# Attention layer of a graph network: row sums one per spread, and four of them behind the exchange of the scores

## What was changed

Before, the first 12 row sums of a group came two by two behind the spreads 11 to 16, and the exchange of the scores came behind the last spread. Now one row sum comes behind each of the spreads 10 to 17, then the exchange of the scores, then the four row sums that are left of the twelve. The wait for the previous group's sum to be merged moves from the spread 11 to the spread 10.

```diff
-                    if k >= 11:
-                        if k == 11 and m:
-                            pe.wait_ge(S3["merged"], s)
-                        for q in range(2):
-                            if now and scores:
-                                sum_rows(s, done, j, now.pop(0), scores, largest)
+                    if k == 10 and m:
+                        pe.wait_ge(S3["merged"], s)
+                    if k >= 10 and scores:
+                        sum_rows(s, done, j, now.pop(0), scores, largest)
+                if scores:
+                    exchange_scores(done3)
                 while now:
                     sum_rows(s, done, j, now.pop(0), scores, largest)
-                if scores:
-                    exchange_scores(done3)
```

## The program it belongs to

```python
feats = jnp.einsum('nf,hfo->hno', x, W)
z = s_self[:, edge_row] + s_neigh[:, edge_col]
e = jnp.where(z > 0, z, LEAKY_ALPHA * z) * adj_val[None, :]

def seg_softmax(e_h):
    m = jax.ops.segment_max(e_h, edge_row, num_segments=N)
    ex = jnp.exp(e_h - m[edge_row])
    s = jax.ops.segment_sum(ex, edge_row, num_segments=N)
    return ex / s[edge_row]
...
def aggregate(alpha_h, feat_h):
    return jax.ops.segment_sum(alpha_h[:, None] * feat_h[edge_col], edge_row, num_segments=N)
```

## The kernel as it stood

| what | before |
|---|---|
| median of 3 runs | 3588.75 us (3584.76 to 3601.11) |
| profiled execution: time | 3595.47 us |
| profiled execution: span in the trace | 3593.7 us |
| TensorE busy | 2676.3 us (74%) |
| VectorE busy | 2399.1 us (67%) |
| ScalarE busy | 1261.2 us (35%) |
| GpSimd busy | 2590.6 us (72%) |

### Profiler output for the unedited kernel

How to read it: one execution, slowest core, us unless ns; L and a number is a source line. 1 busy time by engine, 2 the same in 40 slices (tenths; PEclk the granted TensorE clock), 3 DMA queues, 4 the chain that set the end, 5 groups by cost and what they waited for, 6 DMA issues and landing times. The chain is left out here.

```text
span 3593.7 us, 57632 instructions
## 1 busy us (share of the span) xinstructions
PE 2676.3 (74%) x15797; PEld 2096.4 (58%) x15797; DVE 2399.1 (67%) x6562; ACT 1261.2 (35%) x4439; POOL 2590.6 (72%) x2719
## 2 busy tenths in 40 slices
PE   5578888888887856777666766647888888888887
PEld 3366666666666634555555555535666666666665
DVE  5578778787787833333333333327989998899987
ACT  4211111111111111111111111115777777777775
POOL 7777777777777747777777777747777777777771
PEclk8799999999999978888888888867999998899988
DMA  4344444444444425555555555534444444444441
GB/s 121 109 112 119 118 116 117 118 119 118 116 117 118 119 78 139 138 137 136 138 137 140 137 139 137 134 82 111 116 115 117 118 118 112 111 118 116 117 115 40
DMA packets 280884, 425.09 MB, mean 118 GB/s; under 512 B 116420, under 2 KB 198994, under 8 KB 280658
## 3 DMA queue, kind: packets, MB, share of 16 engines
q0 software_dynamic: 126560, 337.39, 36.2%
q1 hardware_dynamic: 108146, 52.91, 5.6%
q10 hardware_dynamic: 46080, 33.84, 2.9%
HBM read 372.96 MB, written 50.94 MB: 118 GB/s over the span
## 5 line engine op out<-in xcount | busy, mean ns | idle before, releaser
L799 POOL DMA_INDIRECT big<-msg,idx x1664 | 1580.0, 950 | 543.3 <-issue 489.9
L1095 PE MATMUL bank<-big,OH 128*128 128x257 f32 x3328 | 962.4, 435 | 291.2 <-DMA big<-msg,idx 291.2
L1285 POOL DMA_INDIRECT big<-msg,gidx x882 | 835.2, 947 | 341.1 <-issue 266.9
L1095 PEld LDWEIGHTS bank<-big,OH 128*128 128x128 f32 x3328 | 688.9, 217 | 422.5 <-DMA big<-msg,idx 301.0
L1408 DVE TENSOR_REDUCE cmax<-bank 128x4 f32<-128x512 f32 x882 | 604.6, 689 | 92.8 <-PE bank L1739 87.9
L1665 ACT ACTIVATE big<-big,pr 128x64 f32<-128x64 f32 x2684 | 651.2, 342 | 0.0
L1752 PE MATMUL bank<-big,OH 128*128 128x260 f32 x1764 | 587.6, 447 | 10.3 <-DVE big L1571 5.6
L1739 PE MATMUL bank<-mixedT,sel 108*128 108x128 bf16 x3528 | 371.0, 235 | 93.3 <-DVE cmax L1408 47.2
L1739 PEld LDWEIGHTS bank<-mixedT,sel 108*128 108x128 bf16 x3528 | 279.2, 105 | 229.1 <-DVE cmax L1408 84.7
L1752 PEld LDWEIGHTS bank<-big,OH 128*128 128x128 f32 x1764 | 330.1, 216 | 41.3 <-ACT big L1665 12.4
L1125 PEld LDWEIGHTS bank<-OH 128*98 128x98 f32 x1664 | 185.8, 167 | 147.0 <-DVE OH L962 87.1
(11 more groups left out here) (266 smaller groups left out, 3748.3 us busy)
## 6 DMA issues: line engine op xcount, KB each, us to landing
big<-msg,idx POOLq DMA_INDIRECT x1664
big<-msg,gidx POOLq DMA_INDIRECT x882
msg<-y ACTq DMA_DIRECT2D x64, 130.0 KB
msg<-y ACTq DMA_DIRECT2D x64, 128.0 KB
root<-y ACTq DMA_DIRECT2D x64, 128.0 KB
root<-root SPq DMA_DIRECT2D x64, 128.0 KB
xw<-in_x SPq DMA_DIRECT2D x64, 128.0 KB
x<-x1n ACTq DMA_DIRECT2D x64, 128.0 KB
```

The costliest lines, as they stand in the source:

```text
L799: pool.indirect_dma_start(out=G[:, j, k, 0:D], out_offset=None, in_=msg[0:NODES, :], in_offset=bass.IndirectOffsetOnAxis(ap=idx[:, j, k:k ...
L1095: ins = pe.matmul(pagg[j][:, 0:D + 1], OH[:, j, k, :], G[:, j, k, 0:D + 1], start=(k == 0), stop=False)
L1285: pool.indirect_dma_start(out=G[:, j, k, 0:D + HEADS], out_offset=None, in_=msg3[0:NODES, :], in_offset=bass.IndirectOffsetOnAxis(ap=gidx[ ...
```

## Measured

The edit saved 0.99% of the run time.

The changed kernel takes 3555.59 us (median of 4 runs, 3553.74 to 3558.75), beside 3589.77 us before in the same comparison: ratio 0.9901, 95% interval 0.9876 to 0.9926, about 34 us. The profiled executions differ by 36.7 us (spans 3593.7 and 3557.0 us).

What follows compares the result with a forecast made beforehand. GpSimd's busy and issue time was taken to bound steps at 22.3 to 22.5 us, down from 23.3: about 0.9 us in 48 steps, 43 us, perhaps a few more from the draining ring. Predicted 3545 us, range 3522 to 3578.

Steps and rivals of the forecast that it cites:

- VectorE is paced by two sums per spread: Step's tail: two row sums behind a spread take 1.10 us, its maximum starts only after them; VectorE waits 1.8 us a step.
- The bound of 0.55 + 0.2 us for a slot with one sum: TensorE's time per spread slot with one row sum, claimed to be below VectorE's 0.69 us maximum.
- GpSimd takes the gain back at about 22.3 us a step: Gathers: GpSimd's busy time plus issue, 574/25.7 = 22.3 us a step, limits steps to 22.3 to 22.5 us, not 21.5.
- The size: 0.9 us a step and 43 us forecast: Attention steps: about 0.9 us less in each of 48 steps, 43 us or 1.2% in all.
- GpSimd's slack before: Gathers before the change: the only slack was 24.7 us of waiting for freed rows, 1.0 us a step.
- a few microseconds while the ring of gathered rows drains: Attention steps: perhaps a few us gained beyond the 43 us while the ring of gathered rows drains.
- what the forecast put at 21.5 us: Attention step if GpSimd did not take back the gain of up to 1.8 us from 23.3 us.
- The four sums behind the exchange fill idle time: Behind the exchange: four sums, 2.2 us as a bound, move into idle time while VectorE makes the next one-hot table.
- The way to a slower kernel: Next step's first two spreads: four sums at lower clock idle VectorE 2.3 us, about 3613 us; chance of over 0.5% slower 0.07.

## Review

### Why the prediction was right, and where its numbers were off

A step handles 18 chunks of 128 edges. For each chunk TensorE makes one spread (L1739), from which VectorE takes a maximum (L1408), and one row sum (L1752), and GpSimd gathers the chunk's rows (L1285) into a ring of four buffers.

The main cause of the measured 34 us: before, VectorE waited for spreads, 67.7 us in 900 us of steady steps (2500 to 3400 us; 1.75 us in each of 38.7 steps of 23.28 us). Of this, counted spread by spread, 52.1 us were waits for the spreads 12 to 17, each of which stands behind two row sums. With one sum per spread the wait falls to 13.1 us (0.33 us in each of 40.1 steps of 22.46 us). What was freed beyond 0.8 us a step did not reach the end, since GpSimd's chain of gathers, 18 x 1.252 us = 22.5 us a step, became the limit. It issued 719 gathers in 900 us without a break, and VectorE then waited 43.0 us of those 900 us for gathered rows:

```profile
L1285 POOL DMA_INDIRECT big<-msg,gidx x719 | 682.2, 949 | 219.0 <-issue 210.5 <-PE bank L1752 4.9 <-DVE gidx L1202 3.7
```

That row is the group of the gathers in the changed kernel from 2500 to 3400 us: 682.2 us of records and 219.0 us of gaps make 901.2 us. VectorE's two waits alone do not balance to 0.82 us: 1.75 - 0.33 less 43.0/40.1 = 1.07 leaves 0.35 us. VectorE's busy time, too, fell from 817.26/38.7 = 21.1 to 832.41/40.1 = 20.8 us a step; why it fell, and what is left, some 0.1 us, was not traced.

**VectorE is paced by two sums per spread.** Held in the main. The forecast says that a spread's maximum starts only after the two sums behind that spread. The trace shows it otherwise: before, a spread that ended at 3024.02 us had its maximum at 3024.06 us, beside the sums from 3023.86 to 3024.96 us. It is the next spread that the sums hold up, and so the next maximum. The forecast also put the whole wait, 1.8 us a step, down to the two sums; in the 900 us, 15.6 of the 67.7 us were waits for the spreads 2 to 5, which stand behind one sum each, in 13 of 39 steps; in each of the 13 TensorE's granted clock was 0.50 there, its level of 1.2 GHz. They are gone as well after the change. The bound of 0.55 + 0.2 us for a slot with one sum was good: the spreads follow each other at 0.72 us where VectorE does not hold them.

**GpSimd takes the gain back at about 22.3 us a step.** Held as a mechanism, and it was the decisive term. With 17 gathers a step in place of 18 (the last chunk's rows not gathered), the changed kernel went from 22.46 to 21.31 us a step (17 x 1.252 = 21.3) and to 3500.55 us, 0.9719 of the kernel before, while the kernel before with 17 gathers stayed at 0.9992 of its time. So the schedule is worth at least 98 us where the gathers allow it (3598.52 - 3500.55, on one chip), and some 34 us where they do not.

**The size: 0.9 us a step and 43 us forecast, 0.82 us and 34 us measured.** Two terms were off, and they partly cancel. The one that was mis-sized is GpSimd's slack before. It was read as the 24.7 us of waiting for freed rows. But a gather comes 0.3 us after the one before it also where it has waited for nothing, and where it has waited for rows or indices the trace puts this gap too under that name: in the changed kernel 14 such waits "for rows" are only 0.3 us each. So 16 x 0.3 = 4.8 us of the 24.7 were no slack: 19.9/25.7 = 0.77 us a step, 37 us in 48 steps. The right floor is the number of gathers times the 1.252 us from one start to the next, 22.5 us, not 22.3; the 42 steps that the gathers paced took 22.59 us each. At that pace alone the 46 steady steps would have gained 46 x (23.28 - 22.59) = 32 us. The other term is what the forecast named and did not count, a few microseconds while the ring of gathered rows drains. That came: the first four steady steps took 21.15 us each, 5.8 us less in all than at 22.59 us, and make up the 37.6 us of the profiled executions. These four steps also show what the forecast put at 21.5 us, the step without the gathers' limit.

**The four sums behind the exchange fill idle time.** True on TensorE, but the kernel does not need that place once there is one sum per spread: with the four sums left in front of the exchange it took 3555.95 us beside the whole change's 3555.59 us (0.988 and 0.9901 of the kernel before in the same comparison), and with 17 gathers 3498.72 us beside 3500.55 us. VectorE was busy with its one-hot table there and needed no spread, as the forecast says. Four sums behind the exchange without one sum per spread (two behind each of four spreads) did as well only while the gathers were the limit: 3558.30 us with 18 gathers, 3516.80 us with 17.

**The way to a slower kernel: the four sums at TensorE's lower clock hold up the next spreads.** It did not happen in the changed kernel: in 900 us VectorE never waited for the first two spreads of a step. It can be seen in the kernel with two sums behind each of the spreads 11 to 14 and four behind the exchange, with 17 gathers: four sums took 3.18 us in one step (the forecast said about 4 us), and VectorE waited 10.8 us in 900 us for the first two spreads of a step, about 0.26 us a step and not 2.3. That kernel took 18 us more than the one with one sum per spread and 17 gathers on the same chip.

Open: with 17 gathers the gathers are still the limit but for the first steps, so how far a whole run could go below 21.3 us a step was not measured. VectorE's own work, 20.6 us a step there (869.91 us in 42.2 steps), leaves little.

### What to carry to other kernels

Where an engine shares its time between feeding another engine and work of its own, spread the own work so thinly that a slot costs less than the consumer's operation; here one row sum per spread did it alone, and then the order behind the last spread was of no matter. Before counting a freed wait as gain, work out every other engine's floor as count times start-to-start interval, not as busy time plus the waits named "issue": an engine that was busy for 437 of 600 us, GpSimd here, had only 0.7 us of 23.3 us to give. A buffer that holds work in advance hides such a floor for the first steps, so the pace is read from steps behind them. An experiment that takes one unit from the suspected limit, in the kernel before and in the kernel after, shows in two runs both who sets the pace and what the change would be worth otherwise.

### What the runs showed of the hardware that was not expected

TensorE can be slower for a while behind a wait. In the changed kernel, a spread (L1739) and its row sum (L1752) on either side of a wait for gathered rows, in TensorE's timeline:

```profile
3024.16 0.40 PE L1739 MATMUL bank<-mixedT,sel 108*128 108x128 bf16 x4
3024.39 0.66 PE L1752 MATMUL bank<-big,OH 128*128 128x260 f32 x2
3026.73 0.41 PE L1739 MATMUL bank<-mixedT,sel 108*128 108x128 bf16 x4 [1.67 <-DVE cmax L1408]
3026.96 1.16 PE L1752 MATMUL bank<-big,OH 128*128 128x260 f32 x2
```

and the two stretches by busy time (us, PE busy, granted clock, DMA share, GB/s):

```profile
3022.00:3026.00 4.00, 3.05 (x27) 1.00 0.40 110
3026.90:3030.50 3.60, 3.60 (x18) 0.53 0.48 131
```

Up to the wait the granted clock is 1.00, the level of 2.4 GHz; behind 1.67 us of idle time it is 0.53, close to the level of 1.2 GHz, and a row sum takes 1.16 us where it took 0.66. The kernel before shows the same without a late gather, behind 1.47 us in which a spread waited for VectorE near a step's start:

```profile
3033.60:3036.40 2.80, 2.80 (x14) 0.53 0.57 142
```

From 2500 to 3400 us the granted clock is 0.92 before, 0.94 after and 0.98 in the changed kernel with 17 gathers.

The record of a gather is also not its transfer. A group's last gather in GpSimd's timeline of the changed kernel:

```profile
3022.48 0.94 POOL L1285 DMA_INDIRECT big<-msg,gidx  x1 [0.30 <-issue]
```

and the chain of waits behind it (start us, us, what):

```profile
3022.48 3.33 DMA big<-msg,gidx
...
3025.83 0.06 DVE z L1392
```

The last gather's record starts at 3022.48 and is 0.94 us long, and its rows are there 3.33 us after that start. The Trainium skill, "Perfetto Trace Analysis", section "DMA Instruction — SWDGE (GPSIMD)", says that the profile's end of such an instruction is when its descriptors have been generated, and not when the data have been moved; the trace agrees, with 0.94 us beside 3.33 us.
